# A gated two-layer transformer block on one core: quantising in two-input forms, and blank fills, mask folds and mask counts at other places

## The edit

Six constants are written once into a small tile. In `quantise`, the forms with one tensor and scalars become forms with two tensors, the second being a broadcast constant or scale column. GpSimd fills both query blanks right after the first tokens are normalised, and `rstd_x(1, ...)` follows the fills. VectorE's statistics of the other 12 token tiles move ahead, to behind the second row maximum of round 0. All four steps of the mask check go to round 1, behind `normalise(2)`, where VectorE next drains a transpose of TensorE. The count matmuls on the mask go behind `keys` and `values` of round 2.

```diff
+        qconst = sb("qconst", [128, 6])
+        QUANT = (1e-5, 127.0, 1.0 / 127.0, MAGIC, MAGIC + 127.0, -MAGIC)
...
             rstd_x(0, 0, 4)
-            rstd_x(1, 4, NT)
...
-            round_(0, 0)
+            pool.wait_ge(xn_ready, 1)
+            blank_queries(0)
+            blank_queries(1)
+            rstd_x(1, 4, NT)
             pool.wait_ge(maskB_loaded, 16)
...
-            for b in range(1, 5):
+            for b in range(5):
                 round_(b, b % 2)
-                if b in (1, 2):
-                    blank_queries(b - 1)
...
+            for n, value in enumerate(QUANT):
+                m = order.mark(nc.vector.memset(qconst[:, n:n + 1], value))
+            dve.wait_ge(dve_order, m)
...
                 for q in range(QT):
-                    m = order.mark(nc.vector.tensor_scalar(xnB[:, q, :], x1[:, q, :], mvB[:, q, 0:1], rstdB[:, q:q + 1],
-                                                           ALU.subtract, ALU.mult))
+                    m = order.mark(nc.vector.scalar_tensor_tensor(xnB[:, q, :], x1[:, q, :], mvB[:, q, 0:1],
+                                                                  rstdB[:, q:q + 1].to_broadcast([128, D]), ALU.subtract, ALU.mult))
...
-                order.link(nc.vector.tensor_scalar(amax[:, :], amax[:, :], 1e-5, None, ALU.max))
+                order.link(nc.vector.tensor_tensor(amax[:, :], amax[:, :], least_col.to_broadcast([128, QT]), ALU.max))
                 order.link(nc.vector.reciprocal(qscale[:, :], amax[:, :]))
-                order.link(nc.vector.tensor_scalar(qscale[:, :], qscale[:, :], 127.0, None, ALU.mult))
-                order.mark(nc.vector.tensor_scalar(dscale[:, :], amax[:, :], ws_col, 1.0 / 127.0, ALU.mult, ALU.mult))
-                for q in range(QT):
-                    m = order.mark(nc.vector.tensor_scalar(xnB[:, q, :], xnB[:, q, :], qscale[:, q:q + 1], MAGIC, ALU.mult, ALU.add))
+                order.link(nc.vector.tensor_tensor(qscale[:, :], qscale[:, :], top_col.to_broadcast([128, QT]), ALU.mult))
+                order.mark(nc.vector.scalar_tensor_tensor(dscale[:, :], amax[:, :], ws_col, per_col.to_broadcast([128, QT]), ALU.mult, ALU.mult))
+                for q in range(QT):
+                    m = order.mark(nc.vector.scalar_tensor_tensor(xnB[:, q, :], xnB[:, q, :], qscale[:, q:q + 1],
+                                                                  magic_col.to_broadcast([128, D]), ALU.mult, ALU.add))
                 dve.wait_ge(dve_order, m)
-                order.link(nc.vector.tensor_scalar(xnB[:, :, :], xnB[:, :, :], MAGIC - 128.0, MAGIC + 127.0, ALU.max, ALU.min))
-                nc.vector.tensor_scalar(xq[:, :, :], xnB[:, :, :], -MAGIC, None, ALU.add).then_inc(xq_ready, 1)
+                order.link(nc.vector.scalar_tensor_tensor(xnB[:, :, :], xnB[:, :, :], MAGIC - 128.0,
+                                                          high_col.unsqueeze(2).to_broadcast([128, QT, D]), ALU.max, ALU.min))
+                nc.vector.tensor_tensor(xq[:, :, :], xnB[:, :, :], unmagic_col.unsqueeze(2).to_broadcast([128, QT, D]),
+                                        ALU.add).then_inc(xq_ready, 1)
...
                     maximum(0, 1)
+                    dve.wait_ge(xrest_loaded, 16)
+                    ln(4, NT)
...
+                if known and b == 1:
+                    dve.wait_ge(rstd_ready, 2)
                 if nxt and not (known and b == 0):
                     normalise(b + 1)
+                if known and b == 1:
+                    for step in range(4):
+                        check(step)
...
                 if known and b == 0:
-                    dve.wait_ge(xrest_loaded, 16)
-                    ln(4, NT)
                     ternary()
-                    dve.wait_ge(rstd_ready, 2)
                 if prev:
                     quantise(b - 1)
-                if known and b == 1:
-                    check(0)
-                    check(1)
                 if known and b == 2:
-                    check(2)
-                    check(3)
                     check_counts()
...
+                    keys(b, p)
+                    values(b, p)
                     if known and b == 2:
                         pe.wait_ge(x1_ready, 2)
                         count_masks()
-                    keys(b, p)
-                    values(b, p)
-                    if known and b == 2:
                         pe.wait_ge(cnt_read, 1)
```

More of the change, by code:

```diff
@@ L159, in build @@
         amax, qscale, dscale = (sb(n, [128, QT]) for n in ("amax", "qscale", "dscale"))
+        qconst = sb("qconst", [128, 6])
+        QUANT = (1e-5, 127.0, 1.0 / 127.0, MAGIC, MAGIC + 127.0, -MAGIC)
+        least_col, top_col, per_col, magic_col, high_col, unmagic_col = (qconst[:, n:n + 1] for n in range(6))
         two = Carver(high)
```

## What the kernel has to compute

```python
x = x + jnp.tanh(g_xattn[0]) * _L0_xattn_ref(_layernorm(x), ctx_1024, W, b)   # proj, scores, softmax, product with ctx
x = x + jnp.tanh(g_ffn[0]) * _L0_ffn_ref(_layernorm(x), packed_weight, weight_scale, bias)
x = x + jnp.tanh(g_xattn[1]) * _L1_xattn_ref(_layernorm(x), ctx_1024, ctx_1024, mask, ...)   # 16 heads
x = x + jnp.tanh(g_ffn[1]) * _L1_ffn_ref(_layernorm(x), router_w, w0, w1, wo)                # top-2 of 8 experts

# _L0_ffn_ref: ternary weights, activations quantised row by row
act_scale = 127.0 / jnp.maximum(jnp.max(jnp.abs(x), axis=-1, keepdims=True), 1e-05)
x_dq = jnp.clip(jnp.round(x * act_scale), -128.0, 127.0) / act_scale
y = jnp.einsum('bsi,oi->bso', x_dq, w) + bias
```

## Where the time went without the edit

| what | value |
|---|---|
| median of 3 executions | 664.73 us (663.7 to 666.41) |
| the profiled execution | 662.97 us, span 661.2 us |
| busy: TensorE (PE) / VectorE (DVE) / ScalarE (ACT) / GpSimd (POOL) | 561.0 / 409.5 / 260.3 / 141.6 us |
| stretch 34.00 to 59.60 us (round 1): PE busy, DVE busy | 21.16, 20.90 of 25.60 us |
| stretch 59.60 to 92.90 us (round 2): PE busy, DVE busy, granted clock | 24.33, 24.96 of 33.30 us, 0.90 |
| stretch 157.00 to 177.00 us (a later round): PE busy, DVE busy, granted clock | 18.89, 16.56 of 20.00 us, 1.00 |

### Its profile

One profiled execution on the slowest core, in us unless ns is written; L12 is line 12 of the kernel. 1 busy time (PEld: TensorE's weight loads), 2 busy tenths in 40 slices (PEclk: granted clock), 3 DMA queues, 4 the chain that ended last, 5 costly groups with the idle time before them and its releaser, 6 DMA issues.

```text
span 661.2 us, 9362 instructions
## 1 busy us (share of the span) xinstructions
PE 561.0 (85%) x2940; PEld 277.6 (42%) x2970; DVE 409.5 (62%) x909; ACT 260.3 (39%) x389; POOL 141.6 (21%) x213
## 2 busy tenths in 40 slices
PE   7796859889976789999999999995077999999987
PEld 3564536556653223333333333333044444444456
DVE  3469687788887888777777787411789222222233
ACT  1441313433430036666657666781023322222211
POOL 1183344334442400010210102202112000000031
PEclk9898989999997569999999999996579999999999
DMA  8542224335610101111111111200000011222002
GB/s 324 224 138 71 71 49 150 125 113 156 192 38 24 48 4 49 48 34 34 32 48 47 32 32 32 101 37 1 0 0 0 0 68 68 75 97 96 0 1 63
DMA packets 31011, 45.03 MB, mean 68 GB/s; under 512 B 3064, under 2 KB 27264, under 8 KB 29824
## 3 DMA queue, kind: packets, MB, share of 16 engines
q1 hardware_dynamic: 30256, 40.76, 19.5%
q10 hardware_dynamic: 720, 3.83, 1.4%
HBM read 35.26 MB, written 9.12 MB: 67 GB/s over the span
## 4 chain that ended last, share of the span: by engine, by line
PE 41%; issue 25%; DVE 24%; ACT 3%; DMA 2%; POOL 2%; SPq 2%; DVEq 1%; POOLq 0%; ACTq 0%
PE PS L1848 8%; PE PS L1833 7%; PE PS L1688 6%; PE PS L1516 5%; DVE low L1223 3%; PE PS L2016 2%; DMA high<-mask_rows 2%; PE PS L1537 2%; DVE qscale L1053 2%; PE PS L1552 2%; DVE nmax L1011 2%; DVE high L1047 1%; PE PS L1858 1%; PE PS L1664 1%; DVE high L1056 1%
## 5 line engine op out<-in xcount | busy, mean ns | idle before, releaser
L1223 DVE TENSOR_REDUCE low<-PS 128x1 f32<-128x400 f32 x256 | 141.0, 570 | 29.6 <-PE PS L1688 26.0
L897 ACT ACTIVATE high<-PS 100x1024 f32<-100x1024 f32 x128 | 127.2, 1024 | 43.9 <-PE PS L1833 43.6
L1688 PE MATMUL PS<-high 125*128 125x400 bf16 x256 | 90.8, 365 | 19.6 <-DVE low L1223 18.0
L1848 PE MATMUL PS<-high 100*32 100x256 f32 x1024 | 81.0, 390 | 0.9 <-ACT low L887 0.6
L1458 DVE TENSOR_TENSOR high<-PS,high 128x512 f32<-128x512 f32 x40 | 27.7, 692 | 77.2 <-PE PS L1975 77.2
L1833 PE MATMUL PS<-high 128*128 128x512 bf16 x226 | 71.5, 387 | 2.5 <-issue 0.5
L1688 PEld LDWEIGHTS PS<-high 125*128 125x128 bf16 x256 | 25.9, 101 | 75.4 <-DVE low L1223 42.2
L1516 PE MATMUL PS<-low 128*128 128x512 f32 (+1 forms) x128 | 51.2, 546 | 3.4 <-ACT low L780 2.7
L1552 PE MATMUL PS<-low 128*128 128x256 f32 (+1 forms) x208 | 52.3, 398 | 0.0
L942 ACT ACTIVATE high<-PS 128x512 f32<-128x512 f32 x40 | 23.9, 597 | 69.3 <-PE PS L1971 69.3
L780 ACT ACTIVATE low<-PS,nmax 128x1601 f32<-128x1601 f32 x16 | 25.5, 1592 | 53.3 <-DVE nmax L1011 53.3
(11 more groups left out here) (216 smaller groups left out, 745.6 us busy)
## 6 DMA issues: line engine op xcount, KB each, us to landing
low<-in_experts_dram SPq DMA_DIRECT2D x8, 1080.0 KB, 4.9
low<-in_ctx_tiles_dram SPq DMA_DIRECT2D x8, 832.0 KB, 5.2
low<-in_ctx_cols_dram SPq DMA_DIRECT2D x8, 800.5 KB, 4.4
high<-k_parts SPq DMA_DIRECT2D x32, 150.0 KB
high<-q_parts SPq DMA_DIRECT2D x32, 96.0 KB
high<-in_mask_head_dram ACTq DMA_DIRECT2D x1, 2400.0 KB, 12.3
k_parts<-high SPq DMA_DIRECT2D x8, 300.0 KB, 2.4
k_parts<-high SPq DMA_DIRECT2D x8, 200.0 KB, 2.6
```

Source lines behind the costliest of these rows:

```text
L897: nc.scalar.activation(probs8[0:TP, h % 8, :], ST[h % 2][0:TP, :], ACT.Exp).then_inc(P_ready, 1)
L1223: nc.vector.tensor_reduce(nm[p][:, at:at + 1], ring.bank(k)[:, 0:TAIL], AX.X, ALU.max, negate=True).then_inc(ring_drained, 1)
L1688: nc.tensor.matmul(claim(ring)[:, 0:TAIL], qaug[p][0:RN, pair, r, 128 * q:128 * q + 128], kaug[p][0:RN, pair, :], start=True, stop=True).t ...
L1848: last = nc.tensor.matmul(PV[32 * j:32 * j + 32, :], vaug[p][:, t, h, :], probs8[0:TP, slot, at:at + S], start=t == 0, stop=t == 3)
```

## On the chip

The edit saved 3.0% of the run time.

The changed kernel takes 645.38 us (median of 4 executions, 642.36 to 646.65), the kernel before 664.92 us beside it. The ratio is 0.970, with a 95% interval of 0.966 to 0.974: 19.5 us, or 3.0%, less. The profiled execution took 644.54 us, with a span of 642.8 us.

A forecast was written before the change was run, and what follows sets the result against it. VectorE was taken to set the end in rounds 1 and 2, TensorE to bound later rounds. Terms of 6, 1.6, 8, 3 and 3 us made 22 us gained, 0 to 3 back: 643.5 us, range 637 to 652.

The forecast's parts named there:

- the two waits of TensorE: Before the ternary matmuls of rounds 1 and 2: TensorE stands 4.62 and 5.98 us, as VectorE holds back the row maximum.
- quantising at 3.5 us: VectorE's quantising step, if two-input forms don't wait for GpSimd: 3.5 us, against 9.4 in rounds 1 and 2, 6.6 to 7.9 later.
- The price of 0.48 us: Time of a two-input form over all 256 columns elsewhere in the kernel, set against the two-column multiply's 2.53 us.
- Round 1: Round 1 of stage one: about 6 us gained if TensorE starts each score half with its own work alone, plus the clock.
- the clock: Round 1's eight score matmuls after the wait need not run at a lower clock: 1.6 us; again counted in round 2.
- Round 2: Round 2 of stage one: about 8 us gained from the wait, the clock, and mask counts no longer holding keys and values.
- Four later rounds: Later rounds, bound by TensorE, which stands only 0.52 us for this chain: four give 3 us together.
- The hand-over to stage two: Passage from stage one to stage two, where score units wait for quantising: 3 us gained.
- The cost in rounds 0 and 1: Folds in round 1's transpose wait may cost 0 to 2 us; early fills beside a normalisation of round 0, 0.5 us.

## Review

### Why the prediction was right, and which of its steps were not

**The main cause.** Stage one runs in rounds, one for each batch. In rounds 1 and 2 VectorE had quantising and the mask folds in its queue before the next row maximum, and TensorE waited for that maximum and the copy behind it. The change shortened the way from the start of quantising to the maximum from 13.4 to 5.3 us in round 1 and from 15.0 to 9.2 us in round 2; TensorE's waits before the ternary matmuls fell from 4.62 to nothing and from 5.98 to 1.65 us. About one half is quantising, which no longer waits for GpSimd's fills (its two-column multiply took 2.53 us before and 0.79 us after): with the two-input forms alone the kernel took 653.84 us, against 664.32 us before, and stage one (up to the matmul that sums the mask flags) ended 9.1 us earlier. The other half is mostly the folds' new place: without new forms and without moved fills, but with the rest of the change, it took 656.41 us and stage one ended 8.2 us earlier; with the folds alone put back into the changed kernel, 654.02 us against 645.38, and stage one ended 5.6 us later. What the rest of these 8.2 us is, the moved statistics or the counts, no run shows apart. 9.1 and 8.2 us are 17.3 us, and the whole change made 16.5 us in stage one.

**What bounds the kernel was read rightly**: the two waits of TensorE were the place where time could be won, and the time, forecast at 643.5 us, came out at 645.38. That the total came so close is in part luck: round 2 and the hand-over to stage two gave 4 us less than forecast, the other terms 2.9 us more, and the gain of the later rounds came in two of them and by a wait that the forecast had not read there (below).

**The step that failed: quantising at 3.5 us, if two-input forms do not wait for GpSimd.** They do wait, for one kind of its instructions. Quantising takes 5.3 to 5.4 us in rounds 1, 3 and 4, and 6.8 to 6.9 us in rounds 2, 5 and 6 (in rounds 5 and 6 6.6 us before). Beside GpSimd's splits of keys and queries, which read SBUF, the on-chip memory, the two normalisations take 1.89 us; in the last quantising, with nothing beside them, 0.60 us. Beside a memset, which reads nothing, a clamp over 256 columns takes 0.43 us, with nothing beside it 0.42 us. The Trainium skill, SBUF — State Buffer, section "Who interferes with whom", says that a VectorE instruction with two SBUF inputs contends with a GpSimd instruction that reads SBUF and not with one that only writes it. This case's traces agree: 1.89 us beside the splits, 0.43 us beside the memset. The price of 0.48 us, from which the prediction worked, came from a step that had no GpSimd work beside it. In round 1 the error cost the sum next to nothing, because between the two score halves TensorE was busy 10.55 of 10.80 us with quantising at 5.3 us. In round 2 it did cost: quantising took 6.9 us, VectorE was busy 13.03 of 14.34 us, and TensorE still stood 1.65 us before the ternary matmuls. How much of the missing 2 us this was, no run shows.

**Moving the fills was not needed beside the forms.** With the fills alone put back stage one ended 1.0 us earlier than in the changed kernel, and the time, 646.89 us, cannot be told from 645.38. In rounds 1 and 2 either the new forms or the moved fills take quantising out of the fills' way: with the old forms alone it took 4.9 and 6.6 us there, with the old place of the fills alone 5.3 and 5.4 us. Only with both put back it took 9.0 and 9.6 us again, and the kernel 656.41 us.

**The terms of the sum, against the two traces:**

- Round 1 was forecast at 6 us and 1.6 us for the clock, 7.6 us together; it gave 8.6 us (7.0 up to the second scores of batch 2, and 1.65 us since these scores took 2.92 instead of 4.57 us: at a granted clock of 1.00, that is 2.4 GHz, instead of 0.65, a mean between 1.2 and 2.4 GHz, behind the wait of 4.62 us).
- Round 2 was forecast at about 8 us and gave 6.0. The scores behind its remaining wait still ran slow (4.71 us at a granted clock of 0.64, before 4.91 us at 0.61; TensorE was busy 2.00 of the 4.38 us in front of them), though the forecast had them at the higher clock, and quantising beside two splits took 6.9 us there. How much of the 6.0 us belongs to the counts is open: with them put back alone stage one ended 2.9 us later, but 1.4 us of that were lost before the counts.
- Four later rounds were forecast at 3 us together, from one round in which TensorE stood 0.52 us. Together they gave 4.0 us, but not evenly: between the starts of the two score halves rounds 3 and 4 gained 2.2 and 2.1 us, rounds 5 and 6 lost 0.2 us each. In rounds 3 and 4 GpSimd sets blanks with a memset of 1.80 us, which held the one-input multiply for 2.53 us. The round that was read has no such memset. With the forms put back alone these two rounds lost their gain again, and the kernel took 648.61 us.
- The hand-over to stage two, the first 45 us behind stage one, was forecast at 3 us and gave 1.0 us. Even that cannot be credited: in the changed kernel and four of those with parts put back this stretch took 43.7 to 46.1 us.
- The cost in rounds 0 and 1 was forecast at 0 to 3 us, and 2.1 us were lost up to the first scores of batch 2: the normalisation beside the fills took 2.14 instead of 0.59 us, and the folds ended so late that TensorE stood 1.23 us before the keys. With the fills put back 0.8 us of it returned. The folds also began late, and the prediction had no term for that: VectorE's unpacking of the ternary weights now runs beside GpSimd's conversion of the mask and took 3.83 instead of 0.44 us, so that the row maximum in front of the folds began at 33.53 us, though its scores were done at 31.62 us. An estimate from these two times is 1.9 us, more than the whole 1.23 us; no run undid it alone.

With 0.9 us gained behind the hand-over, 8.6 + 6.0 + 4.0 + 1.0 + 0.9 - 2.1 = 18.4 us, the difference of the two spans.

### What to carry to other kernels

Before an instruction of VectorE is rewritten because GpSimd holds it, see what GpSimd runs beside it: a form with two SBUF inputs passes a memset, but not an instruction that reads SBUF, and beside the latter it is no better than the one-input form (the two normalisations 1.89 us in the new form, 1.82 us in the old). Two remedies for one collision do not add up: run each alone and both together before counting both. And work that only has to be done sometime, such as a check, belongs in a gap of its engine that ends on another engine's work; it is worth measuring whether it fits, as here TensorE stood 1.23 us for it. Moving one engine's work also moves what it collides with: here the unpacking, at which the change was not aimed, grew from 0.44 to 3.83 us.

### What the runs showed of the hardware that was not expected

GpSimd can be held by VectorE just as well: beside the folds a select took 3.43 us, with VectorE idle 1.10 us.

A one-input VectorE step that waited did not get in between two GpSimd instructions that follow one another: in the kernel with the old forms the two-column multiply began at 98.63 us behind a split that ran to 99.38 us, and it ended at 101.16 us, with a memset (to 101.14 us) that had begun at 99.33 us, later than itself.

The last loop of the kernel, the same code in all runs, took 24.68 to 24.70 us in four of the profiled executions and 26.34 to 27.40 us in the four others. Its windows in the changed kernel and in the one with the fills put back (columns as above):

```profile
618.10:642.80 24.70, 19.82 (x112) 17.00 (x112) 8.99 (x16) 3.07 (x8) 8.20 (x8) 0.98 0.15 43
```

```profile
618.40:645.80 27.40, 22.76 (x112) 19.23 (x112) 8.99 (x16) 3.07 (x8) 8.22 (x8) 0.88 0.13 39
```

The granted clock is 0.98 in the one and 0.88 in the other; TensorE's first eight combining matmuls took 1.99 us at 1.00 (2.4 GHz) and 3.78 us at 0.50 (1.2 GHz), behind the same wait of 1.90 us in front of the loop's first matmuls. The first scores differ likewise, 5.82 us at a granted clock of 1.00 and 7.51 us at 0.77. So differences of whole times below some 3 us say little of one part here, and marks inside the trace have to decide.
